# Second batch's frontend in the prologue, shifted splits and taps, and value and output products of two groups every fourth step

### What is the reference?

```python
x = x + attention(layernorm(x))          # per batch, 16 heads:
    # q_latent = layernorm(h @ q_a_w.T)*w + b        (192 wide)
    # q_nope, q_rope = q_latent @ q_b_w.T, rope(q_latent @ q_rope_w.T)
    # kv_latent (64 wide, layernorm) and k_rope = h @ kv_a_w.T
    # k_nope, v = kv_latent @ kv_b_w.T
    # probs = softmax((q . k) / sqrt(192)); out = (probs @ v) @ o_w.T
x = x + ffn(layernorm(x))                # silu(x Wg) * (x Wu) @ Wd; the three weights
                                         # are interpolated from control points
x = x + convblock(layernorm(x))
x = x + ffn(layernorm(x))                # the same interpolated weights
```

### Which lines change?

The frontend of batch 1 moves forward: its statistics and normalisation are computed in the prologue, its transpose stands between the second and the third query, its two latent products both stand in step 1 (the second in bank O), and its key and query transposes and splits stand side by side in step 3 (the query's in bank U). Query weights of the second half are split after the first row maxima of step 0. The low parts of the rope weights of the first half are computed by VectorE and not GpSimd. In later batches VectorE normalises the first latent tile (`z_norm`) in step 6 and not in step 7, and the splits stand earlier within their steps. The taps of all batches but the last move one step later, and their loads are issued before the store of the rows. The value products of two groups, in banks U and S1A, and the output products of two earlier groups stand together at every fourth step, with a fourth buffer for the sums. A small set of prologue matmuls on zeros goes from 32 to 20.

```diff
@@ -54,7 +54,7 @@
 SPARE = KVL - 1
-USUMS = 3
+USUMS = 4
@@ -243,6 +245,24 @@
+        def links(t, dj):
+            return FE_LINKS * dj - (FE_X if t.b + dj else 0)
+        def groups_at(n):
+            if n % 4 == 0 and 4 <= n < LAST:
+                return [n // 2 - 2, n // 2 - 1]
+            return [n // 2 - 1] if n in (LAST - 2, LAST) else []
+        def u_bank(m):
+            return S1A if m % 2 and m < GROUPS - 1 else U
+        def tap_step(b, m):
+            return m if b == NB - 1 else m + 1
         BLOCKS = [(Wg, Wu, Wd, FFN // P, 0, 0), (Cz, Cx, Co, CONV // P, NCH, NCH * FFN // P),
@@ -259,7 +279,7 @@
         SWB = [5, 4, 5, 4, 5, 4, 0, 5, 4, 3, 5, 4]
-        JB = [(2, 3), (6, 7)]
+        JB = [(2, 3), (4, 7)]
@@ -326,9 +346,6 @@
                 t.need(pe, xn_done, 1, dj + 1)
                 t.need(pe, f_lo, 5, 5 * dj)
-                if dj == 1:
-                    pe.wait_ge(rope_mul, LEAD)
-                    pe.wait_ge(qnope_done, LEAD)
                 for k in range(KT):
                     for i in range(TT):
@@ -363,11 +380,9 @@
                     t.need(pe, f_lo, 5, 5 * (dq // 8) + (5 if dq else 4))
-                if bank is F:
-                    pe.wait_ge(f_lo, 5)
                 if t.b == 0 and dq in (0, 4):
                     pe.wait_ge(wq_lo, 2 * (dq // 4) + 2)
-                    pe.wait_ge(wqr_lo, dq // 4 + 1)
+                    pe.wait_ge(wqr_lo[dq // 4], dq // 4 + 1)
                 if dq >= LEAD or t.b > 0:
@@ -386,6 +401,8 @@
                 if n > 0:
                     pe.wait_ge(max_done, n)
+                if n % 4 == 2 and 6 <= n < LAST:
+                    pe.wait_ge(u_copied, n // 2 - 1)
                 for j in range(2):
                     last = pe.matmul(S1[i][:, j * SEQ:(j + 1) * SEQ], lhsT=QT[0][:, slot, i * P:(i + 1) * P, j],
@@ -409,11 +426,13 @@
                 pe.wait_ge(exp_done, 4 * m + 4)
-                if m > 0:
-                    pe.wait_ge(u_copied, m)
+                if m > 1:
+                    pe.wait_ge(u_copied, m - 1 if m < GROUPS - 1 else m)
+                if u_bank(m) is S1A:
+                    pe.wait_ge(max_done, 2 * m + 4)
                 for k in range(TT):
                     for j in range(2):
-                        last = pe.matmul(U[j * KVL:(j + 1) * KVL, :], lhsT=zkn[:, (m // 4) % 3, k, 0:KVL],
+                        last = pe.matmul(u_bank(m)[j * KVL:(j + 1) * KVL, :], lhsT=zkn[:, (m // 4) % 3, k, 0:KVL],
                                          rhs=E[:, m % 2, k, j, :, :].rearrange("p e q -> p (e q)"),
@@ -456,12 +475,13 @@
                 t = Step(b, b)
-                if n == 1:
-                    turn_x(t, 1)
                 if s == 2 and 1 <= b < NB - 1:
...
                     turn_q(t, 1)
+                if n == 3:
+                    turn_k(t, 1)
+                    turn_q(t, 1, U)
                 if n + 1 < LAST:
@@ -470,21 +490,17 @@
                     query(t, s + LEAD)
-                if n == 2:
-                    latents(t, 1, 1)
-                if n % 2 == 0 and 0 <= n // 2 - 1 < GROUPS:
-                    values(n // 2 - 1)
-                if n % 2 == 0 and 0 <= (n - 6) // 2:
-                    output((n - 6) // 2)
+                for m in groups_at(n):
+                    values(m)
+                for m in groups_at(n) if n < LAST - 2 else range(GROUPS - 2, GROUPS) if n == LAST else ():
+                    if m >= 2:
+                        output(m - 2)
                 if 0 < n < LAST:
...
                     key_scores(n, 1)
-                if n == 3:
-                    turn_k(t, 1)
                 if n == 1:
                     latents(t, 1, 0)
-                if n == 3:
-                    turn_q(t, 1)
+                    latents(t, 1, 1, O)
                 if 2 <= n <= PAIRS // 2 + 1:
@@ -591,12 +607,12 @@
             turn_x(t0, 0)
             keep_warm(8)
-            join_query(0, 0)
-            join_query(0, 1)
             pe.wait_ge(wa_lo, 1)
             latents(t0, 0, 0)
             latents(t0, 0, 1, S1B)
-            keep_warm(32)
+            join_query(0, 0)
+            join_query(0, 1)
+            keep_warm(20)
             pe.wait_ge(zkn_ones, 1)
             pe.wait_ge(wq_lo, 2)
@@ -604,7 +620,9 @@
             pe.wait_ge(wq_padded, 1)
             for q in range(LEAD):
-                query(t0, q, (Q, ST1, ST0, F)[q])
+                query(t0, q, (Q, ST1, ST0, U)[q])
+                if q == 1:
+                    turn_x(t0, 1)
             for i in range(TT):
                 row_scores(0, i)
@@ -674,7 +692,7 @@
                 if m >= USUMS:
                     act.wait_ge(o_added, m - USUMS + 1)
-                copy(usum[:, m % USUMS, :], U).then_inc(u_copied, 1)
+                copy(usum[:, m % USUMS, :], u_bank(m)).then_inc(u_copied, 1)
             def tap_products(t, m):
@@ -706,37 +724,40 @@
                 t = Step(b, b)
-                if n == 1:
+                if n == 0:
+                    exps(0, 0)
+                    exps(0, 1)
                     split_x(t, 1)
-                if n == 4:
+                if s == 2 and 1 <= b < NB - 1:
+                    split_k(t, 1)
+                if s == 3 and 1 <= b < NB - 1:
                     split_q(t, 1)
+                if n == 3:
+                    split_k(t, 1)
+                    split_q(t, 1, U)
                 if 3 <= n <= PAIRS // 2 + 2:
...
                     split_x(t, 2)
-                if s == 2 and 1 <= b < NB - 1:
-                    split_k(t, 1)
                 if n + LEAD < LAST:
                     q_nope(t, s + LEAD)
-                if s == 3 and 1 <= b < NB - 1:
-                    split_q(t, 1)
-                if n == 0:
-                    x_norm(t, 1)
                 if s == 2 and b >= 1 and b + 2 < NB:
                     x_norm(t, 2)
-                if n % 2 == 0 and s < TAPS and n < LAST:
-                    tap_products(t, s)
-                if n % 2 == 0 and 0 <= n // 2 - 1 < GROUPS:
-                    u_copy(n // 2 - 1)
-                if n < LAST:
+                taps = [m for m in range(TAPS) if n < LAST and tap_step(b, m) == s]
+                for m in taps:
+                    if n % 2 == 0 and s > 0:
+                        tap_products(t, m)
+                for m in groups_at(n):
+                    u_copy(m)
+                if 0 < n < LAST:
                     exps(n, 0)
                     exps(n, 1)
-                if n % 2 == 1 and s < TAPS and n < LAST:
-                    tap_products(t, s)
+                for m in taps:
+                    if n % 2 == 1 or s == 0:
+                        tap_products(t, m)
                 if n == 3:
-                    split_k(t, 1)
                     x_norm(t, 2)
@@ -774,19 +795,21 @@
             split_x(t0, 0)
+            query_weights_rope(0)
             query_weights(0, 0)
             query_weights(0, 1)
-            query_weights_rope(0)
             split_q(t0, 0, ST0, 1)
             split_k(t0, 0, 1)
+            x_norm(t0, 1)
+            q_nope(t0, 0, Q)
             query_weights_rope(1)
-            for q in range(LEAD):
-                if q == 3:
-                    q_split(0)
-                q_nope(t0, q, (Q, ST1, ST0, F)[q])
+            q_nope(t0, 1, ST1)
+            q_nope(t0, 2, ST0)
+            q_split(0)
+            q_nope(t0, 3, U)
             query_weights(1, 0)
+            q_split(1)
             query_weights(1, 1)
-            q_split(1)
             for n in range(LAST + 1):
@@ -867,6 +895,13 @@
+            def query_weights_rope():
+                heads = slice(0, HG)
+                dve.wait_ge(wqr_hi, 1)
+                minus(Wq1[1][:, heads, KVL:P], wqr1_s[:, heads, :], Wq1[0][:, heads, KVL:P])
+                minus(Wq2l[0:QK2, heads, KVL:P], wqr2_s[0:QK2, heads, :], Wq2s[0:QK2, heads, KVL:P]).then_inc(wqr_lo[0], 1)
             def values_weights():
@@ -930,50 +965,47 @@
                     q_rest(n + 1)
-                if n == 1:
-                    split_x(t, 1)
-                if n == 2:
-                    z_norm(t, 1, 0)
                 if n + 1 < LAST:
                     maxima(n + 1)
-                if n == 4:
-                    split_q(t, 1)
+                if n == 0:
+                    rope(t, 3, U)
+                    query_weights(1, 0)
+                    query_weights(1, 1)
+                    split_x(t, 1)
                 if s == 5 and more:
                     split_x(t, 2)
-                if n == 0:
-                    x_stats(t, 1)
-                    x_aggregate(t, 1, None)
+                if n == 3:
+                    split_k(t, 1)
+                    split_q(t, 1, U)
+                if s == 2 and 1 <= b < NB - 1:
+                    split_k(t, 1)
+                if s == 3 and 1 <= b < NB - 1:
+                    split_q(t, 1)
+                if s == 6 and more:
+                    z_stats(t, 2, 0)
```

(127 more changed lines are left out.)

### What did one profiled run look like?

How to read it: one execution, slowest core, us unless ns; L and a number is a source line. 1 busy time by engine, 2 the same in 40 slices (tenths; PEclk the granted TensorE clock), 3 DMA queues, 4 the chain that set the end, 5 groups by cost and what they waited for, 6 DMA issues and landing times.

```text
span 777.7 us, 12536 instructions
## 1 busy us (share of the span) xinstructions
PE 735.9 (95%) x4272; PEld 605.3 (78%) x4272; DVE 463.1 (60%) x838; ACT 366.1 (47%) x696; POOL 283.7 (36%) x252
## 2 busy tenths in 40 slices
PE   9777999899899989999899999999999999999997
PEld 8664777677677777777667888888788888888886
DVE  3774677867767776867575453635566564536232
ACT  3365566673866757476566333323133333333321
POOL 6776476666667666666452000000000100000000
PEclk9997999999999999999999999999999999999999
DMA  9142233324124232322411300000000000000000
GB/s 274 52 109 63 68 92 70 101 46 131 42 57 118 62 98 56 96 55 53 116 36 49 137 1 1 0 0 1 1 1 0 1 1 1 27 1 27 1 27 28
DMA packets 51784, 40.79 MB, mean 52 GB/s; under 512 B 32400, under 2 KB 40208, under 8 KB 51600
## 3 DMA queue, kind: packets, MB, share of 16 engines
q1 hardware_dynamic: 51584, 39.75, 19.3%
q10 hardware_dynamic: 144, 0.33, 0.1%
HBM read 26.16 MB, written 2.23 MB: 37 GB/s over the span
## 4 chain that ended last, share of the span: by engine, by line
PE 74%; DVE 8%; DMA 6%; issue 4%; SPq 3%; POOL 2%; ACT 2%; DVEq 0%; ACTq 0%; POOLq 0%
PE ps L83 18%; PE ps L84 18%; PE ps L85 17%; PE ps L433 6%; PE ps L416 6%; DMA ctrl_s<-in_ctrl 3%; PE ps L286 3%; DVE Qt L899 3%; PE ps L390 2%; DVE negmax L880 2%; DMA rsum<-usum 1%; PE ps L377 1%; DMA wqb_s<-in_wqb 1%; PE ps L378 1%; SPq L1319 1%
## 5 line engine op out<-in xcount | busy, mean ns | idle before, releaser
L1033 DVE SCALAR_TENSOR_TENSOR htmp<-ps,silu 128x512 f32<-128x512 f32 x64 | 44.3, 692 | 141.7 <-PE ps L85 131.7
L880 DVE TENSOR_REDUCE negmax<-ps 128x4 fp32r<-128x1024 f32 x64 | 78.2, 1221 | 74.7 <-PE ps L390 74.4
L1236 POOL TENSOR_TENSOR mrstd<-mvare,half 128x4 f32<-128x4 f32 x12 | 16.4, 1369 | 266.2 <-DVE mvare L1010 266.2
L619 ACT ACTIVATE H_hi<-htmp 128x512 fp32r<-128x512 f32 x80 | 50.6, 632 | 127.8 <-DVE htmp L1033 127.8
L761 ACT ACTIVATE silu<-ps 128x512 f32<-128x512 f32 x80 | 47.9, 598 | 107.1 <-PE ps L85 107.1
L1196 POOL TENSOR_TENSOR rows_s<-rows_s,sprod 128x768 f32<-128x768 f32 x40 | 73.9, 1847 | 54.4 <-ACT sprod L619 54.4
L668 ACT ACTIVATE E<-ps 128x512 f32<-128x512 f32 x128 | 73.8, 595 | 39.5 <-PE ps L85 33.9
L1147 POOL TENSOR_TENSOR Qt<-Qt,turned 128x512 f32<-128x512 f32 x64 | 83.2, 1299 | 13.2 <-issue 6.5
L899 DVE TENSOR_TENSOR Qt<-ps,cs_s 64x1024 f32<-64x1024 f32 x63 | 77.3, 1228 | 4.5 <-PE ps L378 2.6
L85 PE MATMUL ps<-Wd_hi,H_lo 128*128 128x256 f32 x256 | 72.4, 283 | 0.0
L84 PE MATMUL ps<-Wd_lo,H_hi 128*128 128x256 f32 x256 | 72.4, 283 | 0.0
(11 more groups left out here) (162 smaller groups left out, 1867.0 us busy)
## 6 DMA issues: line engine op xcount, KB each, us to landing
rB<-rdram SPq DMA_DIRECT2D x64, 128.0 KB, 3.0
turned<-Qt SPq DMA_DIRECT2D x126, 64.0 KB, 2.0
basis_s<-in_basis SPq DMA_DIRECT2D x8, 768.0 KB, 4.8
Wn<-rows_s SPq DMA_DIRECT2D x8, 384.0 KB, 3.3
X<-in_x SPq DMA_DIRECT2D x8, 256.0 KB, 3.3
QT_hi<-negmax SPq DMA_DIRECT2D x128, 1.0 KB, 2.0
wo_s<-in_wo SPq DMA_DIRECT2D x4, 512.0 KB, 4.1
out_x<-X SPq DMA_DIRECT2D x4, 512.0 KB, 2.9
```

The costliest lines, as they stand in the source:

```text
L619: return act.activation(dst, src, ACT.Copy, **kw)
L880: dve.tensor_reduce(negmax[:, n % 2, :, :], ps[:, 0:2, :].rearrange("p i (j k) -> p i j k", k=SEQ), AX.X, ALU.max, negate=True).then_inc(m ...
```

### What were the times without the change?

| what | value |
|---|---|
| time, median of 3 runs | 783.63 us (781.92 to 786.31) |
| the profiled execution's own time | 779.75 us |
| its span | 777.7 us |
| TensorE (PE) busy | 735.9 us, 95% of the span |
| VectorE (DVE) busy | 463.1 us, 60% |
| ScalarE (ACT) busy | 366.1 us, 47% |
| GpSimd (POOL) busy | 283.7 us, 36% |
| TensorE clock granted, mean | 0.99 |

### What was predicted before the run?

TensorE was taken to bound the kernel; 7 us of startup waits, 2 us of slow clock and 5 us of steady waits made 14 us, from 783.6 to 769.6 us, between 759 and 781 us 8 times in 10.

### Did it help?

Slower: a run takes 2.2% more time than it did.

| | before | after |
|---|---|---|
| time, median | 784.59 us (4 runs) | 801.75 us (4 runs) |
| ratio | | 1.0217 (95% interval 1.0183 to 1.0251) |
| span of the profiled execution | 777.7 us | 797.9 us |
| PE busy in the span | 735.9 us | 739.8 us |
| start of the first row maxima | 30.0 us | 29.4 us |

A forecast was written before the change was run, and what follows sets the result against it.

The forecast's parts named there:

- moves work without removing any: Steady steps: standing value and output products of two groups together at every fourth step, counted as nothing.
- The startup, forecast at 7 + 2 = 9 us: Startup, batch 1's frontend: 7 of 9.8 us of TensorE waits gone, plus 2 of 3.1 us from slow clock.
- The three waits named: Startup: TensorE waits 4.2 us for normalised x, 3.5 us for the keys' low part, 2.1 us for the query latent.
- The steady steps, forecast at 5 us: Steady steps: earlier normalisation in step 6 and earlier splits take away 5 of 8.1 us of TensorE waits.
- The waits for the rotated part and the split query: Steady steps: TensorE waits 5.0 us for the latent tile's rotated part, 3.1 us for the split query latent.
- The other side: Bunching: three steps without products cover exponentials less; 15 bunches at 2.2 us add 33 us, giving 802.6 us.
- slower: Whole kernel: the outcome of being slower by over 0.5%, given a chance of 0.09.

### Why was the prediction wrong?

**Main cause: grouping value and output products of two groups at every fourth step costs about 20 us.** The change was forecast to save 14 us and cost 17. With the grouping taken out and all else of the change kept, the kernel took 780.4 us (ratio to before 0.9974); with the grouping alone put into the kernel before, it took 804.2 us (1.0259). The change as a whole has 1.0217. The failed step of the prediction is the one that said that standing two groups together "moves work without removing any" and counted it as nothing. The work is the same, but its place is not: it is what covers TensorE's round through the other engines. In the kernel before every second step held value and output products; in the changed one three steps of four hold none. Each short step needs its row scores, then VectorE's maxima (1.22 us), then two DMA issues of 0.6 us and the landing (2.0 us in the page's median), before the scores can go on. Over 48 steps, from the row maxima of pair 11 to those of pair 59, TensorE's idle time rose from 16.9 us to 30.2 us, and four steps took 24.39 us and not 22.98. That the short steps have room was shown by filling them: 172 matmuls on zeros in 43 of them, an estimated 21 us, left the time at 801.28 us against 801.75. TensorE's busy time in the attention rose by 8.9 us in place of idle time; as I read it, the clock, at 1.00 and not 0.97, made up for the rest.

**More than half of it goes through the DMA queue.** The inverted sums of two groups are spread by four DMAs and not two, 2.46 us of issues, and these stood ahead of the row maxima in a step that has no product to cover the wait. The maxima of one step, ready at 370.0 us, were issued only at 372.36 us, and TensorE waited 2.89 us. In the changed kernel this delay has a median of 2.23 us at every fourth pair, where it was 0.58 us before. With the row maxima put ahead of the spreads in the queue, and nothing else changed, the kernel took 788.03 us, and the ratio to the kernel before fell from 1.0217 to 1.0071: some 11.5 of the 17 us that it was slower. The clock has a part in that: of 13.2 us saved over these 48 steps, 5.6 us were TensorE's busy time, which fell as the clock went from 0.97 to 1.00. The same swap in the kernel before, where two spreads stand ahead, cost 5 us (787.97 against 782.95 us), so it is no gain by itself. With the values still in pairs but one output product at each even step, the kernel took 778.94 us (0.9952), with the four spreads still ahead of the maxima and a delay of 2.6 us. This fits a delay that costs time only where no product covers it. The Trainium skill says, on the page DMA: Bandwidth & Descriptors, in the section Anatomy of one DMA — SWDGE (gpsimd) path, that a transfer issued on GpSimd's path has a fixed part of about 2.0 us, most of it completion. The row maxima's 1 KB is issued by SyncE and not GpSimd, and lands a median of 2.0 us after its issue as well; what part of that is completion no run here shows.

**The startup, forecast at 7 + 2 = 9 us: 7.4 to 7.7 us.** At pair 7 the products done are the same as in the kernel before, and the row maxima began at 76.0 us in the changed kernel and at 75.7 us with the grouping undone from step 6, against 83.4 us before. In the latter run the lead was 5.0 us by pair 9 (91.6 against 96.6 us), after TensorE had waited 3.9 us for GpSimd to normalise the sums of the first two groups, which stay together there. The three waits named, for the normalised x, the low part of the keys and the query latent, are gone, but others took their place, the longest of 5.1 us for the folded value weights. One window of 10 us is still at 0.66 of the clock, where two were at 0.64 and 0.85.

**The steady steps, forecast at 5 us: nothing.** The waits for the rotated part and the split query (8.1 us) went to zero, and no time came of it: without the grouping four steps take 23.37 us against 22.98. They were waits in a round that other work sets as well: TensorE's idle time over the 48 steps was 19.7 us against 16.9. Most of its waits there have no releaser in the trace; the one that I followed ended as the row maxima's DMA landed. The 5.0 us of the startup that were left at pair 9 are lost again on the way: the last maxima begin at 404.6 us in both kernels. Two steps hold more than the 5 us: the intervals to pairs 35 and 51 take 7.81 and 8.40 us against 5.07 and 4.74. What held these two back I have not tested.

**The other side was named and mis-weighed.** The sentence on the bunching said that three steps without products leave too little to cover the round, at 2.2 us a bunch and 802.6 us, and the time came out at 801.75. That the numbers are so close is luck: the price was that of a wait for the exponentials, and these waits went from 5.0 us to none, while those for VectorE's rope product (13.0 us) and the row maxima's DMA (11.5 us) came in their place. I gave all of "slower" 0.09, without asking what a short step's floor is. The trace of the kernel before had it: odd steps, without value and output products, took 5.0 us in the mean, some with frontend work, where their own scores and query are about 3.1 us of TensorE (from start to start, the next pair's row scores 0.48, the query 1.2, the scores 1.4).

**The clock has a part, and idle time the larger one.** The changed kernel has 0.97 in the attention and the kernel before 1.00. Over the same 48 steps, with 1466 and 1465 matmuls, TensorE's busy time is 262.55 us against 258.81: 3.7 of the 17.1 us. The other 13.3 us are idle time. With the short steps filled the clock was 1.00 and the time the same; what the slow stretches took by themselves stays open, since the filling added work too.

**Still open** are the 5 us by which the changed kernel with the row maxima ahead of the spreads is slower than the kernel before (788.03 against 782.91 us); the trace of that kernel shows waits of 15.2 us for VectorE's rope product and 11.6 us for the maxima ahead of the paired values in S1A, 6.8 us of these in one wait that ends at 397 us.

### What carries over to other kernels?

Independent work of the engine that bounds a kernel is cover for the round trips of the others; collecting it in one step gives the long step nothing and takes the cover from the short ones. Before moving such work, work out the floor of a step without it, from the reduction, the DMA issues and the landing in the trace, and set it beside the work that stays. When a batch of small DMAs is doubled, look for what stands behind it in the same in-order queue, and put the transfer that the critical engine waits for first, but test it: the swap that gave some 11.5 us in one schedule cost 5 us in the other.

### What did the runs show of the hardware?

VectorE's subtraction that splits the queries (two inputs and its output in SBUF) has a median of 698 ns in the changed kernel and a longest of 2191 ns; in the kernel before 693 and 1715 ns. In 110 to 425 us of the changed kernel (shortest, median and longest in ns):

```profile
L821 DVE TENSOR_TENSOR QT_lo<-Qt,QT_hi x50: 674/698/2191, 112.9 to 420.0; 128x512 fp32r<-128x512 f32 x50
```

The six longest of the changed kernel, of 1.74 to 2.19 us, lie where two operations of GpSimd with inputs in SBUF, an addition into the rows and one into the queries, run back to back, as here:

```profile
205.23 1.85 POOL L1226 TENSOR_TENSOR rows_s<-rows_s,sprod 128x768 f32<-128x768 f32 x1
205.44 2.19 DVE L821 TENSOR_TENSOR QT_lo<-Qt,QT_hi 128x512 fp32r<-128x512 f32 x1
207.05 1.72 POOL L1178 TENSOR_TENSOR Qt<-Qt,turned 128x512 f32<-128x512 f32 x1
```

The subtraction began 0.21 us after GpSimd's first addition and ended 0.55 us after that addition's end, somewhat less than its own shortest length of 0.67 us. Each of the six ends 0.55 us after the end of an addition of GpSimd. GpSimd's second addition is longer too, 1.72 us where the median of its kind is 1.29 us. The Trainium skill, on the page SBUF — State Buffer, in the section SBUF: two separate sides, says that VectorE and GpSimd share a pair of ports, that an operation with two inputs in SBUF on VectorE waits for a GpSimd operation that reads SBUF, and that the pair is locked for the whole instruction. The rows agree in these cases. No run here isolated it, and it is not shown as a cause of the measured time.
